# Layer norm with in-projection and the depthwise convolution with the gate as one stage of turns and lagging steps

### What is the reference?

```python
h = _ln(xb, ln1_g, ln1_b)                 # over the 64 channels
xz = h @ in_proj_w                        # 64 -> 256
xm, z = jnp.split(xz, 2, axis=-1)
xm = xm.transpose(0, 3, 1, 2)
xm = lax.conv_general_dilated(xm, dw_w, (1, 1), [(1, 1), (1, 1)],
                              dimension_numbers=('NCHW', 'OIHW', 'NCHW'), feature_group_count=DIN)
xm = jax.nn.silu(xm + dw_b[None, :, None, None])
...                                       # four directions of scans over xm
yv = yv * jax.nn.silu(z)
```

### Which lines change?

The two stages become one, with no barrier between. It is made of four turns of layer norm and projection, and steps of the depthwise convolution that lag behind them: none in turn 0, steps 0 and 1 in turn 1, 2 to 5 in turn 2, 6 to 9 in turn 3, 10 to 15 after it. A step's second half works on the chunk one further on (`of_step`), as its output overwrites `base`. Within a turn the first step stands, on VectorE and ScalarE, between the centring and the Ln and Exp or scaling; on TensorE the first step stands between the means and the variances, the second between the variances and the projection. `pst` and `pxm` shrink from four PSUM banks to two each, with waits of the matmuls on the reader two chunks back; `pdw` and `pz` take the other four. ScalarE loads the table of Ln and Exp and then that of Silu in every turn. The on-chip loops over turns and steps are now written out.

```diff
-def stage_layernorm_in_proj(nc, io, keep, img, y, base, hn, xmp):
+def stage_layernorm_depthwise(nc, io, keep, img, y, base, hn, xmp, xm):
+    PE_TAPS = 3
+    TURNS = HCH // Q
+    ADDED = 2 * (TAPS - PE_TAPS)
+    steps_of = [[j for j in range(HCH) if min((j + 2) // Q + 1, TURNS) == i] for i in range(TURNS + 1)]
...
-        pst = ctx.enter_context(nc.psum_tensor(fresh("d_pst"), [P, Q, N], F32))
-        pxm = ctx.enter_context(nc.psum_tensor(fresh("d_pxm"), [P, 4, N], F32))
...
-def stage_depthwise(nc, io, keep, hn, xmp, xm):
...
+        pst = ctx.enter_context(nc.psum_tensor(fresh("d_pst"), [P, 2, N], F32))
+        pxm = ctx.enter_context(nc.psum_tensor(fresh("d_pxm"), [P, 2, N], F32))
+        pdw = ctx.enter_context(nc.psum_tensor(fresh("d_pdw"), [P, 2, N], F32))
+        pz = ctx.enter_context(nc.psum_tensor(fresh("d_pz"), [P, 2, N], F32))
...
+            def of_step(j, half):
+                return j if half == 0 else (j + 1) % HCH
+            def columns(j, half):
+                at = half * HALF + of_step(j, half) * N
+                return slice(at, at + N)
+            def source(j, half, tap):
+                row = of_step(j, half) * ROWS + tap // 3 + half * HR
+                return xmp[:, row:row + ROWS, tap % 3:tap % 3 + W]
...
+                for i in range(TURNS):
+                    for j in steps_of[i][:1]:
+                        store_gates(j)
+                    store_base(i)
+                    for j in steps_of[i][1:]:
+                        store_gates(j)
+                for j in steps_of[TURNS]:
+                    store_gates(j)
...
+                def means(i):
+                    for q in SLOTS:
+                        n = Q * i + q
+                        wait(pe, "dev_ready", n - 1)
+                        wait(pe, "ln_ready", Q * i - 1 + (q % 2))
+                        pe.matmul(pst[:, q % 2, :], avg[:, :], y[:, chunk(i, q)], start=True, stop=True)\
+                            .then_inc(s["mean_ready"], 1)
+                def variances(i):
+                    for q in SLOTS:
+                        n = Q * i + q
+                        wait(pe, "sq_ready", n + 1)
+                        wait(pe, "dev_ready", Q * i + 3 + q % 2)
+                        wait(pe, "ln_ready", n - 1)
+                        pe.matmul(pst[:, q % 2, :], avg[:, :], sq[:, q, :], start=True, stop=True)\
+                            .then_inc(s["var_ready"], 1)
+                def project(i):
+                    for q in SLOTS:
+                        wait(pe, "h_ready", Q * i + q + 1)
+                        for half in range(2):
+                            wait(pe, "padded_ready", 2 * (Q * i + q) + half - 1)
+                            pe.matmul(pxm[:, half, :], wx[:, half * P:(half + 1) * P], hn[:, chunk(i, q)],
+                                      start=True, stop=True).then_inc(s["proj_ready"], 1)
+                def step(j):
+                    if j == 0:
+                        pe.wait_ge(s["diag_ready"], PE_TAPS)
+                        pe.wait_ge(s["pad_ready"], 4)
                     for half in range(2):
-                        after(pe, s["tap_added"], ADDED * (i - 1) + half + 1)
+                        wait(pe, "padded_ready", 2 * min(of_step(j, half) + 2, HCH))
+                        wait(pe, "tap_added", ADDED * (j - 1) + half + 1)
                         for tap in range(PE_TAPS):
-                            last = pe.matmul(pdw[:, half, :], diag[:, tap * P:(tap + 1) * P], source(i, half, tap),
+                            last = pe.matmul(pdw[:, half, :], diag[:, tap * P:(tap + 1) * P], source(j, half, tap),
                                              start=(tap == 0), stop=(tap == PE_TAPS - 1))
                         last.then_inc(s["dw_ready"], 1)
-                        after(pe, s["gate_ready"], 2 * (i - 1) + half + 1)
-                        pe.matmul(pz[:, half, :], wz[:, half * P:(half + 1) * P], hn[:, bass.ds(i * N, N)],
+                        wait(pe, "gate_ready", 2 * (j - 1) + half + 1)
+                        at = of_step(j, half) * N
+                        pe.matmul(pz[:, half, :], wz[:, half * P:(half + 1) * P], hn[:, at:at + N],
                                   start=True, stop=True).then_inc(s["z_ready"], 1)
+                pe.wait_ge(s["cst_loaded"], 48)
+                for i in range(TURNS):
+                    means(i)
+                    for j in steps_of[i][:1]:
+                        step(j)
+                    variances(i)
+                    for j in steps_of[i][1:2]:
+                        step(j)
+                    project(i)
+                    for j in steps_of[i][2:]:
+                        step(j)
+                for j in steps_of[TURNS]:
+                    step(j)
+            @block.scalar
+            def _(act):
+                def squares(i):
+                    for q in SLOTS:
+                        wait(act, "dev_ready", Q * i + q + 1)
+                        act.activation(sq[:, q, :], hn[:, chunk(i, q)], ACT.Square).then_inc(s["sq_ready"], 1)
+                def roots(i):
+                    act.preload_act_table_set(LNEXP)
+                    for q in SLOTS:
+                        wait(act, "var_ready", Q * i + q + 1)
+                        act.activation(rs[:, q, :], pst[:, q % 2, :], ACT.Ln, bias=eps[:, :]).then_inc(s["ln_ready"], 1)
+                    for q in SLOTS:
+                        wait(act, "ln_ready", Q * i + q + 1)
+                        act.activation(rs[:, q, :], rs[:, q, :], ACT.Exp, scale=-0.5).then_inc(s["rstd_ready"], 1)
+                    act.preload_act_table(ACT.Silu)
+                def pad(i):
+                    for q in SLOTS:
+                        for half in range(2):
+                            wait(act, "proj_ready", 2 * (Q * i + q) + half + 1)
+                            src = pxm[:, half, :].rearrange("p (r x) -> p r x", x=W)
+                            row = (Q * i + q) * ROWS + 1 + half * HR
+                            act.activation(xmp[:, row:row + ROWS, 1:W + 1], src, ACT.Copy)\
+                                .then_inc(s["padded_ready"], 1)
+                def step(j):
+                    for half in range(2):
+                        wait(act, "z_ready", 2 * j + half + 1)
+                        wait(act, f"gate_stored{half}", 16 * j)
+                        act.activation(gate[:, half, :], pz[:, half, :], ACT.Silu).then_inc(s["gate_ready"], 1)
+                    for half in range(2):
+                        wait(act, "tap_added", ADDED * (j + 1) - 1 + half)
+                        if half == 0:
+                            wait(act, "y_added", Q * (j // Q + 1))
+                        else:
+                            wait(act, f"base_stored{of_step(j, 1) // Q}", 32)
+                        act.activation(xm[:, columns(j, half)], acc[:, 2 * (j % 2) + half, :], ACT.Silu,
+                                       bias=dww[:, TAPS:TAPS + 1]).then_inc(s["xm_ready"], 1)
+                act.preload_act_table(ACT.Silu)
+                act.wait_ge(s["dw_cst_loaded"], 32)
+                for i in range(TURNS):
+                    squares(i)
+                    for j in steps_of[i][:1]:
+                        step(j)
+                    roots(i)
+                    pad(i)
+                    for j in steps_of[i][1:]:
+                        step(j)
+                for j in steps_of[TURNS]:
+                    step(j)
...
+                for i in range(TURNS):
+                    centre(i)
+                    if i == 0:
+                        dve.wait_ge(s["dw_cst_loaded"], 32)
+                        for tap in range(PE_TAPS):
+                            dve.tensor_scalar(diag[:, tap * P:(tap + 1) * P], keep["ident"][:, :],
+                                              dww[:, tap:tap + 1], None, ALU.mult).then_inc(s["diag_ready"], 1)
+                        dve.wait_ge(s["cst_loaded"], 48)
+                    for j in steps_of[i][:1]:
+                        step(j)
+                    scale(i)
+                    add_base(i)
+                    for j in steps_of[i][1:]:
+                        step(j)
+                for j in steps_of[TURNS]:
+                    step(j)
...
-            stage_layernorm_in_proj(nc, io, keep, img, y, base, hn, padded)
-            stage_depthwise(nc, io, keep, hn, padded, xm)
+            stage_layernorm_depthwise(nc, io, keep, img, y, base, hn, padded, xm)
```

More of the change, by code:

```diff
@@ L607, in stage_layernorm_in_proj @@
         rs = sb("rs", [P, Q, N])
-        pst = ctx.enter_context(nc.psum_tensor(fresh("d_pst"), [P, Q, N], F32))
-        pxm = ctx.enter_context(nc.psum_tensor(fresh("d_pxm"), [P, 4, N], F32))
+        diag = sb("diag", [P, PE_TAPS * P])
+        dww = sb("dww", [P, TAPS + 1])
+        wz = sb("wz", [P, 2 * P])
+        gate = sb("gate", [P, 2, N])
+        acc = sb("acc", [P, 4, N])
```

(151 more changed lines are left out.)

### What did one profiled run look like?

How to read it: one execution, slowest core, us unless ns; L and a number is a source line. 1 busy time by engine, 2 the same in 40 slices (tenths; PEclk the granted TensorE clock), 3 DMA queues, 4 the chain that set the end, 5 groups by cost and what they waited for, 6 DMA issues and landing times. The chain is left out here.

```text
span 36907.5 us, 608874 instructions
## 1 busy us (share of the span) xinstructions
PE 27018.7 (73%) x140200; PEld 17762.7 (48%) x140200; DVE 33252.0 (90%) x31271; ACT 26940.4 (73%) x65684; POOL 28447.7 (77%) x17524
## 2 busy tenths in 40 slices
PE   4577777777767777677777777777777777776666
PEld 3345553555535555355544555445554455534444
DVE  2289997999969999799987999799997999979999
ACT  1168885788848888488875888668885888845555
POOL 6569993899929999299974999569993899936665
PEclk7789998899989999899998999889998899987777
DMA  4356664666646666466654666556664666644444
GB/s 120 91 172 201 205 205 140 196 203 205 204 139 197 204 205 201 141 198 205 204 185 154 199 205 205 161 178 202 204 205 135 201 204 204 204 127 154 161 163 156
DMA packets 3067315, 6684.61 MB, mean 181 GB/s; under 512 B 645626, under 2 KB 1424348, under 8 KB 3058532
## 3 DMA queue, kind: packets, MB, share of 16 engines
q1 hardware_dynamic: 2624228, 5467.96, 44.9%
q0 software_dynamic: 442368, 1208.55, 11.4%
HBM read 6049.07 MB, written 625.80 MB: 181 GB/s over the span
## 5 line engine op out<-in xcount | busy, mean ns | idle before, releaser
L1417 POOL TENSOR_TENSOR f_hc<-f_hs,f_hc 128x1024 f32<-128x1024 f32 x8192 | 19405.7, 2369 | 1842.0 <-DVE f_hs L1365 1713.1
L1365 DVE TENSOR_TENSOR_SCAN f_hs<-f_da,f_hs,f_pb 128x512 f32<-128x512 f32 x15872 | 19495.9, 1265 | 0.0
L1251 ACT ACTIVATE f_da<-f_dt,aneg 128x512 f32<-128x512 f32 x16384 | 10902.7, 713 | 2740.9 <-DVE f_hs L1365 2699.8
L1103 PE MATMUL f_py<-ident,f_hc 128*128 128x128 f32 x65536 | 9747.3, 297 | 1430.7 <-POOL f_hc L1417 1424.3
L1092 PE MATMUL f_pb<-f_parts,sel 96*128 96x512 bf16 x16384 | 6539.7, 419 | 5666.1 <-DVE f_hs L1365 5642.0
L1376 DVE TENSOR_TENSOR f_pb<-f_pb,f_dtu 128x1024 f32<-128x1024 f32 x8192 | 9915.1, 1210 | 290.0 <-PE f_pb L1092 280.2
L1103 PEld LDWEIGHTS f_py<-ident,f_hc 128*128 128x128 f32 x65536 | 8387.8, 154 | 2834.3 <-POOL f_hc L1417 2305.1
L1405 POOL DMA_INDIRECT f_g<-table,f_now x8064 | 7888.7, 978 | 2290.7 <-issue 1395.1
L1270 ACT ACTIVATE f_g<-f_g,f_wrow 128x64 f32<-128x64 f32 x32256 | 8391.9, 336 | 0.0
L1092 PEld LDWEIGHTS f_pb<-f_parts,sel 96*128 96x128 bf16 x16384 | 1620.6, 101 | 9568.3 <-DVE f_hs L1365 8643.9
L1135 PE MATMUL f_pcv<-f_smp,f_wc 128*64 128x128 f32 x16128 | 2688.1, 310 | 133.2 <-ACT f_smp L1278 104.7
(11 more groups left out here) (198 smaller groups left out, 22267.3 us busy)
## 6 DMA issues: line engine op xcount, KB each, us to landing
f_hc<-crows SPq DMA_DIRECT2D x8192, 512.0 KB, 3.6
ysum<-f_ybuf SPq DMA_DIRECT2D x1024, 256.0 KB, 4.1
f_ybuf<-ysum SPq DMA_DIRECT2D x768, 256.0 KB, 4.3
f_g<-table,f_now POOLq DMA_INDIRECT x8064
table<-a_rows SPq DMA_DIRECT2D x32, 2112.0 KB, 15.5
gatebuf<-e_gate SPq DMA_DIRECT2D x256, 256.0 KB, 2.1
h_sm<-ysum SPq DMA_DIRECT2D x224, 256.0 KB, 3.0
h_gate<-gatebuf SPq DMA_DIRECT2D x224, 256.0 KB, 3.1
```

Source lines behind the costliest of these rows:

```text
L1103: last = pe.matmul(py[:, b * P:(b + 1) * P], hc[:, p, at:at + P], ident[:, :], start=(p == 0 and j == 0 and b == 0), is_transpose=True, st ...
L1251: act.activation(da[:, n % 4, :], dt[:, x.slot, :], ACT.Exp, scale=keep["aneg"][:, x.k * DST + n:x.k * DST + n + 1])\
L1365: dve.tensor_tensor_scan(turn(hs[:, n, :], x), turn(da[:, at, :], x), turn(pb[:, at, :], x), 0.0 if begins else hs[:, n, last_col:last_col ...
L1417: pool.tensor_tensor(hc[:, p, :], hs[:, 2 * p:2 * p + 2, :].rearrange("p a b -> p (a b)"), hc[:, p, :], ALU.mult).then_inc(s["hc_ready"], 1)
```

### How fast was the old version?

| what | value |
|---|---|
| time, median of 3 (lowest, highest) | 36925.23 us (36909.04, 36945.83) |
| the profiled execution: its own time, its span | 36909.33 us, 36907.5 us |
| VectorE (DVE) busy over the span | 33252.0 us, 90% |
| ScalarE (ACT), TensorE (PE), GpSimd (POOL) busy | 26940.4, 27018.7, 28447.7 us |
| mean granted TensorE clock | 0.881 |

### Faster or slower?

Change in run time: +0.39%.

The changed kernel takes 37082.48 us (median of 7 runs, 37063.47 to 37122.80) against 36935.75 us of the kernel before (7 runs): a ratio of 1.0039, with a 95% interval from 1.0029 to 1.0049. It is slower by 147 us, about 18 us for each of the eight images.

The account below looks back on a forecast made before the run. It took VectorE to bound these stages: 169 us work and 56 idle, about 226 with the tail, plus 10 for the clock, 236 an image. That is 18 more, 144 for eight, shaded to 115: 37040 us, range 36910 to 37130.

Parts of the forecast that it names:

- VectorE's work at 169 us an image: In the merged stages: 16 steps at 8.1 us and four turns at 9.5 us, kept as before by the change.
- its idle time, 56 us: VectorE's idle sum for one image after the change: 15 + 3 x 12 + 5 us, against 51 before.
- The barrier's 11 us: Between the two old stages: VectorE's idle time at the barrier, 11 us an image, is removed by the merge.
- Ln and Exp stay exposed behind the Silu and the table load: In each turn scaling waits for Ln and Exp, begun after Silu and a 1.28 us load: about 6 us idle.
- First-half and second-half taps: In each turn's first step, behind projection and means on TensorE: VectorE waits about 2 us, then 2.7, some 5 in all.
- The third step of turns 2 and 3: The projection sits ahead of this step on TensorE, so each of these turns loses 2.7 us more.
- Turns 1 to 3 were added up at 12 us each: VectorE's idle time in the three later turns entered the idle sum as 3 x 12 us.
- Turn 0 idles 15 us: The first turn of an image overlaps nothing, so VectorE idles about 15 us there, head included.
- The clock adds 10 us: TensorE idles before each turn's late variances and a turn's last means, so its clock falls: 10 us more an image.
- The prediction's 236 us: Time of these stages for one image after the change: about 226 us with the tail, plus 10 for the clock.
- Eight images gave it 144 us more: Whole kernel: 18 us more for each image, or 144 us for eight.
- shaded that to 115: Whole kernel: the predicted slowdown of 144 us for eight images was lowered to 115 us.

### Why was the prediction right, and where its sizes were off?

The forecast was 37040 us, within 36910 to 37130, with slower by over 0.2% at 0.68. Measured were 37082 us, 0.39% slower.

**The main cause.** VectorE sets the pace of these stages, and the change left its work as it was (busy 33252 us before, 33266 after) while its waits there grew from 543 to 683 us over eight images: by 120 for TensorE's taps, 88 for the means and 22 for Exp, less 91 at the barrier that is gone. What keeps the merge from paying for the new waits is ScalarE's order, the largest term that one edit moves: in each of turns 1 to 3, Ln and Exp stand behind the step's Silus, which end only when VectorE has added its last tap. So VectorE finishes a step and then waits 7.6 to 7.9 us for Exp. With Ln and Exp moved ahead of the Silus, and nothing else changed, the kernel took 36926 us, as fast as before (ratio 0.9998, 0.9989 to 1.0008), and that wait fell from 233.5 to 44.2 us. That wait is not the whole difference to the kernel before, which waited 211.8 us for Exp too. What is new is the price of the two-bank rings, that is, of the PSUM tiles for statistics and projection cut from four banks to two: put into the two old stages, with the next turn's means behind the projection as that cut was written, they alone cost 145 us (37083 us). How much of it is the banks and how much the place of the means no run parts. The lagging steps could hide such waits; where they were put they hid 97 us of the wait for the means, and cost 91 us at the taps and 44 at Exp (against a kernel with all four turns first and all steps behind them).

**The sum for one image.** The prediction kept VectorE's work at 169 us an image and added its idle time, 56 us and 10 more for TensorE's clock. The first image's trace has 71 us of idle time. Term by term:

- The barrier's 11 us go away: right. The wait of 90.6 us over eight images has no counterpart after.
- Ln and Exp stay exposed behind the Silu and the table load, about 6 us a turn: right in kind, and 7.6 to 7.9 us in size. That size holds the variances of a turn's last two chunks, which wait until Ln has read their banks and then run at half clock; the prediction priced those with the clock.
- First-half and second-half taps cost 2 and 2.7 us in each turn's first step: the trace has 1.89 and 2.69 in turns 1 and 2, and 2.86 and 2.69 in turn 3.
- The third step of turns 2 and 3 loses 2.7 us behind the projection: mis-sized. Both halves waited, 1.87 and 2.69 us in turn 2, 1.57 and 2.68 in turn 3.
- Turns 1 to 3 were added up at 12 us each, but the terms named for them, 6, 2 and 2.7, make 10.7. The 4 us without a source happen to match the 4 us that VectorE waited for the means inside these turns, which had no term of their own.
- Turn 0 idles 15 us: mis-sized, and the largest miss. It was 20: 5.4 at the head, 1.8 in the centring, 5.5 for Exp, 7.4 for the means of turn 1. TensorE's projection took 10.22 us there, after 4.36 us of idleness, with a granted clock of 0.50 in its first 4 us; before the change it took 7.13 us in that place.
- The clock adds 10 us: near the size. With TensorE kept busy through the waits for Ln the stages were 53 us shorter over eight images, 7 us each; the slow projection of turn 0, 3 us longer than before the change, was left in that run.

The prediction's 236 us compare with 240.4. That the sum came so close is in part luck: turn 0 and the third steps were counted 5 and 3 us too low, and 4 us had no source. Eight images gave it 144 us more; it then shaded that to 115 with no row behind it, which moved the number away: 147 were measured.

**What it missed.** It had no term for the two-bank rings beyond the late variances and the clock. That the rings, with the means pushed behind the projection, cost as much as the whole change showed only when they were tried alone. Nor had it a figure for the lag itself: with all turns first and all steps after them the stages took 1897 us against 1939, so the placing cost 5 us an image over no interleaving.

The Trainium skill, page "Perfetto Trace Analysis", section "Optimization Strategy", says that interleaving regimes with different bottlenecks may help, and that a repeated bubble on the engine that should be saturated can mean too little SBUF or PSUM for the next tile. On the first, interleaving as written here cost 5 us an image. On the second, the trace agrees in part: the bubble of 7.6 to 7.9 us repeats in turns 1 to 3, and the rings cost 145 us when tried alone, but the bubble at Exp went with a change of order, with the banks left at two.

### What carries over to other kernels?

This rests on one kernel. Where two stages are laced into one, look at the engines that are not the bottleneck: a piece of the lagging stage that ends with the bottleneck's last instruction must not stand ahead of what the bottleneck needs next. Put the producer of its next input first and the consumer of its last output behind. Price what the merge takes away to fit (banks, the early means) by trying it alone in the old kernel: here it cost 145 us, and the barrier that was saved 91.

### What did the runs show of the hardware?

A switch of ScalarE's table cost little more than the load. In turn 1 of the changed kernel's first image two Silus began at 1838.92 and took 1.39 us, the load began at 1840.32 and Ln at 1841.62: 1.30 us in all, with work behind the load at once. With the loads left out the stages were 1.4 us a turn shorter. The Trainium skill, page "ScalarE: Activation LUTs", section "What ACT_TABLE_LOAD costs", has about 1283 ns for the load, which the trace has too, and 2.66 us with a drain for each switch, which it does not; the measurement decides.

The long stretches between the stages have two paces. In the run with TensorE kept busy, the same slice of 211 us of the scans reads so in two images (busy of PE, PEld, DVE, ACT, POOL; PEclk, DMA share, GB/s):

```profile
11308.00:11519.00 211.00, 162.02 (x915) 110.45 (x914) 211.00 (x187) 186.39 (x478) 198.80 (x122) 0.91 0.64 197
```

```profile
15742.00:15953.00 211.00, 160.19 (x883) 111.30 (x881) 203.12 (x180) 176.45 (x454) 190.50 (x118) 0.89 0.59 187
```

In the second VectorE is not full and gets 180 instructions done, not 187, with fewer on every engine. Such an image took 24 to 35 us longer. One of seven stretches was so in the changed kernel's trace (4232.9 us), two in that with Ln and Exp ahead (4227.2 and 4226.9), two here (4223.7 and 4235.1), and none before, with the table loads left out, with the turns first or with the rings alone (there the longest took 4213.4 us). What sets the pace stays open, as no run here bears on it. It blurs differences of some 30 us between launch times here; the stage totals do not hold it.
